# Expert matrices kept on chip and copied per tile by a register, with 128-row tiles in both tiled expert stages

## The edit

In both tiled stages SyncE now loads the matrices of all 8 experts (and in x1 the 8 output biases) once, without waiting for the routing. For each tile VectorE and ScalarE each read the expert number into a register of their own; VectorE copies the input matrices (1024 columns in x0, 514 with the biases in x1) from that store into one of 4 buffers, and ScalarE copies the output matrix (512 columns). Two of the buffers lie in the room of the normalised rows. The copies of the first three tiles come ahead of the tile loop, the copy for tile i+3 inside step i. Stage x1 has 128-row tiles, 39 of them instead of 23. VectorE adds the output bias straight from the store. Apart from that, in all three routers one of the products that make `in_tile` (5 in x0, 2 in x1 and x2) goes from VectorE to ScalarE, as a scaling by a per-partition number.

```diff
         iota(self.tile_iota[:], [[1, self.NH]])
-        iota(self.parts[:, 0, :], [[0, KT]], up=1)
+        iota(self.partition[:], [[0, 1]], up=1)
         iota(self.parts[:, 1, :], [[0, K], [1, NT]])
...
         pe.wait_ge(self.tile_ready, 1)
+        pe.wait_ge(self.partition_ready, 1)
         per = KT // self.LO_CHUNKS
...
         a.copy(self.by_expert[b % 2][:], self.p_by_expert).then_inc(self.by_expert_ready, 1)
+
+    def scalar_partition(self, a):
+        a.wait_ge(self.consts, 1)
+        a.wait_ge(self.hit_ready, 1)
+        a.activation(self.in_tile[:, :, 0, :], self.hit[:], ACT.Copy, scale=self.partition[:, 0:1]).then_inc(self.partition_ready, 1)
 
...
         v.tensor_tensor(self.hit[:], bc(self.tile_iota[:], per_slot), self.hi[:].unsqueeze(2).broadcast_to(per_slot), ALU.is_equal)
-        v.drain()
-        for i in range(self.NV):
+        v.drain().then_inc(self.hit_ready, 1)
+        for i in range(1, self.NV):
             v.tensor_tensor(self.in_tile[:, :, i, :], self.hit[:], self.parts[:, i, :].unsqueeze(2).broadcast_to(per_slot), ALU.mult)
...
     NX = 8 // TB
-    NW = 5 if gated else 4
-    WCOLS = wts.shape[2]
+    NW = 4
+    NE, WCOLS = wts.shape[0], wts.shape[2]
     W2 = WCOLS - DC * D
     with ExitStack() as ctx, Signals(nc) as signals:
         sb = lambda n, shape, dt=F32: ctx.enter_context(nc.sbuf_tensor(f"{name}_{n}", shape, dt))
         sem = lambda n: signals(f"{name}_{n}")
-        wbuf = [sb(f"w{p}", [P, WCOLS]) for p in range(NW + gated)]
-        w1 = [w[:, 0:DC * D].rearrange("p (c n) -> p c n", c=DC) for w in wbuf]
-        w3 = [w[:, DC * D:2 * DC * D].rearrange("p (c n) -> p c n", c=DC) for w in wbuf]
-        w2 = [w[:, W2:WCOLS].rearrange("p (c n) -> p c n", c=DC) for w in wbuf]
-        SHARED, SHARED_AT = NW, (0, 1, 2, 3, 6)
-        bo = [sb(f"bo{p}", [P, D]) for p in range(NW)] if not gated else None
+        weights = sb("weights", [P, NE, WCOLS])
+        SHARED_AT = (0, 1, 2, 3, 6)
+        shared = weights[:, NE - 1, :]
+        shared_1, shared_3, shared_2 = (shared[:, at:at + DC * D].rearrange("p (c n) -> p c n", c=DC)
+                                        for at in (0, DC * D, W2))
+        bo = sb("bo", [P, E, D]) if not gated else None
         xin = [sb(f"xin{p}", [P, TB, D]) for p in range(NX)]
...
         router = Router(nc, ctx, sh, signals, name + "r", kind, gate, bias, attn, rows, router_banks, gated, tile)
+        room = router.xn[:].rearrange("p t d -> p (t d)")
+        wbuf = [room[:, p * WCOLS:(p + 1) * WCOLS] for p in range(2)] + [sb(f"w{p}", [P, WCOLS])[:] for p in range(2, NW)]
+        w1 = [w[:, 0:DC * D].rearrange("p (c n) -> p c n", c=DC) for w in wbuf]
+        w3 = [w[:, DC * D:2 * DC * D].rearrange("p (c n) -> p c n", c=DC) for w in wbuf]
+        w2 = [w[:, W2:WCOLS].rearrange("p (c n) -> p c n", c=DC) for w in wbuf]
         x_in = [sem(f"x_in{p}") for p in range(NX)]
-        w_in, w2_in = ([sem(f"{n}{p}") for p in range(NW)] for n in ("w_in", "w2_in"))
+        w_in, w_ready, w2_ready = sem("w_in"), sem("w_ready"), sem("w2_ready")
         stored = [sem(f"stored{p}") for p in range(2)]
         ws_in, sg_s, g_s, u_s, h_s, o_s, y_s = (sem(n) for n in ("ws_in", "sg_s", "g_s", "u_s", "h_s", "o_s", "y_s"))
         scaled, turned, xT_ready, g_ready, u_ready, sg_ready, h_ready, o_ready, y_ready = (
             sem(n) for n in ("scaled", "turned", "xT_ready", "g_ready", "u_ready", "sg_ready", "h_ready", "o_ready", "y_ready"))
-        W2_DMAS = 1 if gated else 2
+        W_DMAS = E + (not gated)
+
+        def expert_of(engine, i):
+            return engine.value_load(sh.tile_expert[0:1, i:i + 1], min_val=0, max_val=E - 1)
+
+        def part(e, at, end):
+            return weights[:, ds(e, 1), at:end].rearrange("p a n -> p (a n)")
+
         with nc.Block() as block:
             @block.sync
             def _(sp):
                 router.sync(sp)
                 if gated:
-                    sp.dma_start(wbuf[SHARED][:], wts[E, :, :]).then_inc(ws_in, 16)
+                    sp.dma_start(weights[:, E, :], wts[E, :, :]).then_inc(ws_in, 16)
                 loads = load_attention(sp, *attn, router.attn_cleared, router.attn_in)
-                sp.wait_ge(router.experts_ready, 1)
-                for i in range(N):
-                    p = i % NW
-                    e = sp.value_load(sh.tile_expert[0:1, i:i + 1], min_val=0, max_val=E - 1)
-                    matrices = wts[ds(e, 1), :, :].rearrange("a p n -> (a p) n")
-                    if i >= NW:
-                        sp.wait_ge(u_ready if gated else h_ready, i - NW + 1)
-                    sp.dma_start(wbuf[p][:, 0:W2], matrices[:, 0:W2]).then_inc(w_in[p], 16)
-                    if i >= NW:
-                        sp.wait_ge(o_ready, i - NW + 1)
-                    sp.dma_start(wbuf[p][:, W2:WCOLS], matrices[:, W2:WCOLS]).then_inc(w2_in[p], 16)
-                    if not gated:
-                        if i >= NW:
-                            sp.wait_ge(y_ready, i - NW + 1)
-                        sp.dma_start(bo[p][:], b_out[ds(e, 1), :].rearrange("a n -> (a n)").partition_broadcast(P)
-                                     ).then_inc(w2_in[p], 16)
+                for e in range(E):
+                    sp.dma_start(weights[:, e, :], wts[e, :, :]).then_inc(w_in, 16)
+                if not gated:
+                    sp.dma_start(bo[:].rearrange("p e n -> p (e n)"), b_out.rearrange("e n -> (e n)").partition_broadcast(P)
+                                 ).then_inc(w_in, 16)
                 sp.wait_ge(router.attn_in, 16 * loads)
...
                     for c in range(DC):
-                        last = project(pe, p_g[0][:, c, :], w1[SHARED], router.xT[b], c * P)
+                        last = project(pe, p_g[0][:, c, :], shared_1, router.xT[b], c * P)
                     last.then_inc(g_s, 1)
 
                 def shared_up(b):
                     if b >= 1:
                         pe.wait_ge(h_s, b)
                     for c in range(DC):
-                        last = project(pe, p_u[0][:, c, :], w3[SHARED], router.xT[b], c * P)
+                        last = project(pe, p_u[0][:, c, :], shared_3, router.xT[b], c * P)
                     last.then_inc(u_s, 1)
...
                     pe.wait_ge(xT_ready, i + 1)
-                    pe.wait_ge(w_in[i % NW], 16 * (i // NW + 1))
+                    pe.wait_ge(w_ready, i + 1)
                     if gated and i == 0:
...
                             shared_y(b - 1)
+                        if b == 3:
+                            router.scalar_partition(a)
                     shared_y(B - 1)
+                else:
+                    router.scalar_partition(a)
+
+                def second_matrix(i):
+                    if i == 0:
+                        a.wait_ge(router.experts_ready, 1)
+                        a.wait_ge(router.xn_stored, 16 * B)
+                        a.wait_ge(w_in, 16 * W_DMAS)
+                    e = expert_of(a, i)
+                    if i >= NW:
+                        a.wait_ge(o_ready, i - NW + 1)
+                    a.copy(wbuf[i % NW][:, W2:WCOLS], part(e, W2, WCOLS)).then_inc(w2_ready, 1)
 
...
 
+                for i in range(NW - 1):
+                    second_matrix(i)
                 copy_turned(0)
...
                         hidden(i + 1)
+                    if i + NW - 1 < N:
+                        second_matrix(i + NW - 1)
                     if i >= 1:
...
                 router.vector_source(v)
+
+                def matrices(i):
+                    if i == 0:
+                        v.wait_ge(router.experts_ready, 1)
+                        v.wait_ge(router.xn_stored, 16 * B)
+                        v.wait_ge(w_in, 16 * W_DMAS)
+                    e = expert_of(v, i)
+                    if i >= NW:
+                        v.wait_ge(u_ready if gated else h_ready, i - NW + 1)
+                    v.tensor_copy(wbuf[i % NW][:, 0:W2], part(e, 0, W2)).then_inc(w_ready, 1)
+                    return e
 
...
                         shared_hidden(b)
+                tile_expert = {i: matrices(i) for i in range(NW - 1)}
+                if gated:
                     for i in range(3):
...
                             product(i + 1)
+                    if i + NW - 1 < N:
+                        tile_expert[i + NW - 1] = matrices(i + NW - 1)
                     v.wait_ge(o_ready, i + 1)
                     if i >= 2:
                         v.wait_ge(stored[p], 16 * (i // 2))
                     if gated:
                         v.tensor_copy(y[p][:], p_o[p][:, 0:TB, :]).then_inc(y_ready, 1)
                     else:
-                        v.tensor_tensor(y[p][:], p_o[p][:, 0:TB, :], bc(bo[i % NW][:], [P, TB, D]), ALU.add).then_inc(y_ready, 1)
+                        v.tensor_tensor(y[p][:], p_o[p][:, 0:TB, :], bo[:, ds(tile_expert.pop(i), 1), :], ALU.add).then_inc(y_ready, 1)
 
...
                 router.scalar_soft(a)
```

(13 more changed lines are left out.)

## What the kernel has to compute

```python
def _L0_ffn_ref(x, gate_w, w1, w2, w3, sw1, sw2, sw3, expert_bias):
    scores = jax.nn.sigmoid((xf @ gate_w.T).astype(jnp.float32))
    _, sel = jax.lax.top_k(scores + expert_bias[None, :], TOP_K)
    ...
    routed = (routed.astype(jnp.float32) * scores_sorted[:, None]).astype(x.dtype)
    for e in range(NUM_EXPERTS):
        m = (expert_ids == e)[:, None]
        h = jax.nn.silu(routed @ w1[e].T) * (routed @ w3[e].T)
        out_r = out_r + jnp.where(m, h @ w2[e].T, jnp.zeros((), routed.dtype))
    shared = jax.nn.silu(xf @ sw1.T) * (xf @ sw3.T) @ sw2.T
    ...

def _moe(x, router_w, w_in, b_in, w_out, b_out):          # layer 1
    probs = jax.nn.softmax(x2 @ router_w, axis=-1)
    top_p, top_e = jax.lax.top_k(probs, K)
    ...
    for e in range(E):
        m = (se == e)[:, None]
        h = h + jnp.where(m, jax.nn.gelu(xd @ w_in[e] + b_in[e]), 0.0)
    for e in range(E):
        m = (se == e)[:, None]
        y = y + jnp.where(m, h @ w_out[e] + b_out[e], 0.0)
    ...
```

## Where the time went without the edit

| what | value |
|---|---|
| time, median of 3 runs | 1953.98 us (1952.02 to 1958.73) |
| the profiled execution | 1950.83 us, its span 1948.8 us |
| PE busy | 1558.2 us (80%), 9528 instructions |
| DVE busy | 1116.2 us (57%) |
| ACT busy | 745.0 us (38%) |
| POOL busy | 384.9 us (20%) |
| mean granted TensorE clock | 0.925 of full |
| read from HBM | 105.79 MB, mean 67 GB/s over the span |
| loads of expert matrices for tiles of x0 and x1, of 512, 256 and 257 KB | 39, 62 and 23 |

### Its profile

How to read it: one execution, slowest core, us unless ns; L and a number is a source line. 1 busy time by engine, 2 the same in 40 slices (tenths; PEclk the granted TensorE clock), 3 DMA queues, 4 the chain that set the end, 5 groups by cost and what they waited for, 6 DMA issues and landing times. The chain is left out here.

```text
span 1948.8 us, 28764 instructions
## 1 busy us (share of the span) xinstructions
PE 1558.2 (80%) x9528; PEld 1234.1 (63%) x9530; DVE 1116.2 (57%) x3144; ACT 745.0 (38%) x2092; POOL 384.9 (20%) x501
## 2 busy tenths in 40 slices
PE   2889978998798787659597997499999687888365
PEld 1777856897686555348476795388787465555232
DVE  4778746232675777531255555433333377888596
ACT  0223322222112999313132443132332037899243
POOL 4000021431530000144362001220000281111000
PEclk9999989999899999869799999699999889999698
DMA  4000021895110000259410004133231230000001
GB/s 130 1 0 0 0 81 44 288 356 190 35 32 1 2 2 2 69 166 295 132 52 4 1 1 155 41 103 88 77 106 35 71 108 1 1 2 1 1 0 43
DMA packets 75987, 132.25 MB, mean 68 GB/s; under 512 B 17456, under 2 KB 46384, under 8 KB 73808
## 3 DMA queue, kind: packets, MB, share of 16 engines
q1 hardware_dynamic: 43904, 76.84, 12.1%
q0 software_dynamic: 11376, 31.08, 5.6%
q10 hardware_dynamic: 20576, 22.68, 3.3%
HBM read 105.79 MB, written 24.77 MB: 67 GB/s over the span
## 5 line engine op out<-in xcount | busy, mean ns | idle before, releaser
L2701 PE MATMUL x_bank<-x_xT,x_wf 128*128 128x320 f32 x512 | 141.2, 437 | 1.4 <-ACT x_xT L2723 1.4
L2712 PE MATMUL x_bank<-x_wp,x_hT 128*128 128x256 f32 x640 | 140.3, 380 | 1.1 <-DVE x_hT L2764 1.1
L2712 PEld LDWEIGHTS x_bank<-x_wp,x_hT 128*128 128x128 f32 x640 | 120.9, 190 | 19.1 <-DVE x_hT L2764 3.0
L2065 ACT ACTIVATE a_pr<-a_pr,a_negmax 128x256 f32<-128x256 f32 x256 | 127.1, 502 | 8.5 <-POOL a_negmax L1910 4.9
L2701 PEld LDWEIGHTS x_bank<-x_xT,x_wf 128*128 128x128 f32 x512 | 98.3, 192 | 42.3 <-ACT x_xT L2723 1.8
L2738 ACT ACTIVATE x_r<-x_bank 128x320 f32<-128x320 f32 x128 | 56.0, 438 | 174.6 <-PE x_bank L2701 174.6
L115 PE MATMUL x_bank<-x_xT,x_w 128*128 128x128 f32 (+1 forms) x808 | 121.3, 301 | 0.5 <-ACT x_xT L1035 0.5
L2764 DVE TENSOR_TENSOR x_hT<-x_r 128x320 f32<-128x320 f32 x128 | 63.0, 492 | 95.5 <-ACT x_r L2738 95.5
L2477 ACT ACTIVATE a_pr<-a_pr,a_negmax 128x128 f32<-128x128 f32 (+1 forms) x256 | 113.4, 449 | 5.5 <-DVEq L2570 2.3
L115 PEld LDWEIGHTS x_bank<-x_xT,x_w 128*128 128x128 f32 x808 | 107.2, 193 | 4.8 <-ACT x_xT L1035 0.7
L123 PE MATMUL x_bank<-x_w,x_hT 128*128 128x256 f32 x404 | 100.6, 385 | 7.6 <-DVE x_hT L1079 7.6
(11 more groups left out here) (598 smaller groups left out, 3584.9 us busy)
## 6 DMA issues: line engine op xcount, KB each, us to landing
x_w<-L_ffn_experts SPq DMA_DIRECT2D x39, 512.0 KB, 5.8
x_w<-L_ffn_experts SPq DMA_DIRECT2D x62, 256.0 KB, 5.0
x_wf<-L_ffn_c_fc SPq DMA_DIRECT2D x8, 1024.0 KB, 6.0
x_wp<-L_ffn_c_proj SPq DMA_DIRECT2D x8, 1024.0 KB, 4.8
x_w<-L_ffn_experts SPq DMA_DIRECT2D x23, 257.0 KB, 4.9
slot_results<-x_y ACTq DMA_DIRECT2D x23, 256.0 KB, 5.0
slot_results<-x_y ACTq DMA_DIRECT2D x8, 640.0 KB, 6.6
slot_results<-x_y ACTq DMA_DIRECT2D x39, 128.0 KB, 5.2
```

Source lines behind the costliest of these rows:

```text
L2065: a.activation(pr[n % 2][:, r, t, :], pr[n % 2][:, r, t, :], ACT.Exp, bias=negmax[n % 2][:, r, t:t + 1], accum_out=rsum[b % 2][:, t, h:h + 1])
L2701: last = pe.matmul(p_g[n % GB], wf[p][:, c, f * P:(f + 1) * P], xT[p][:, c, half * HALF:(half + 1) * HALF], start=(c == 0), stop=(c == DC ...
L2712: last = pe.matmul(p_o[t % 2], hT[:, f, t * P:(t + 1) * P], wp[p][:, f, :], start=(f == 0), stop=(f == FC - 1))
```

## Expected

TensorE was taken to bound the tile loops (39.91 of 40 us busy in x0, 20.00 of 20 in x1). Terms 8 + 5 + 2 + 2.5 + 0.5 = 18 less, from 1954 to 1936 us, 8 times in 10 between 1924 and 1953.

## Measured

The kernel now needs 1.3% less time.

The kernel takes 1928.18 us (median of 4 runs, 1927.84 to 1930.57) against 1953.0 us (median of 4 runs, 1948.2 to 1958.73): 24.8 us less, a ratio of 0.9874 with an interval of 0.9846 to 0.9903. The profiled execution has a span of 1926.1 us against 1948.8. PE is busy 1548.3 us, DVE 1154.4, ACT 799.9; 70.65 MB are read from HBM instead of 105.79.

What follows compares the result with a forecast made beforehand.

Steps and rivals of the forecast that it cites:

- x1, loop and last tile: Stage x1's tile loop: pitch 2.05 us, 80 us for 39 tiles against 88 for 23, 8 saved; shorter last tile, 2 off.
- the feared case: x1 loop: register read and copies don't overlap on ScalarE, pitch 2.6 us, loop 101 us, kernel 1957; slower given 0.08.
- x1, start: Start of x1: second tile's rows came 3.1 us late behind matrix loads; smaller gathers and no loads take 5 us off.
- Both named reasons: Start of x1: smaller gathers and no matrix loads, together 5 us off.
- Routing in x1 and x2: Routers: one of two products of 3.29 us together leaves VectorE, 1.5 us off in x1 and 1 in x2.
- the shared expert would cover the product in x0: x0 routing: TensorE's shared expert covers the product moved off VectorE, so no saving was counted there.
- the mis-sized term: Stage x0: 2.5 us added by copies, 3 given back by fewer late rows and quicker stores; 0.5 in the sum.
- Entry to the tiles: x0 before its tiles: three matrix copies of 1.1 us ahead of the scaling, three ScalarE copies behind; 2.5 us added.
- Loop: x0 tile loop: stays TensorE's, VectorE rising from 1.0 to 2.1 us of 2.9; fewer late rows, quicker stores return 3.
- The forecast's opening claim: Tile loops of x0 and x1: TensorE sets the end, so most of the traffic removed is not on the path.

## Looking back

### Why the prediction was right, and where it was off

Forecast were 1936 us, 18 less, in a range of 1924 to 1953; measured were 1928.2, 24.8 less than the 1953.0 of before. The main cause, worth 11.1 of the 24.8 us, is what the forecast named: in stage x1 tiles of 128 rows have less padding (39 x 128 = 4,992 rows through TensorE instead of 23 x 256 = 5,888), and the matrices on chip let TensorE profit from it. That loop, from its first tile product to its last result, went from 90.6 to 79.5 us. With the store on chip but 256-row tiles it took 91.5 us and the kernel 1946.66; with 128-row tiles but a load of the matrices from HBM for each tile the loop took 114.6 us and the kernel 1970.15, TensorE being busy 15.00 of 20 us with the DMA engines full. Neither half gives the 11 us.

- **x1, loop and last tile: 8 + 2 forecast, 11.1 + 0.7 measured.** The time from one tile to the next was put at 2.05 us, in case ScalarE's register read was not hidden; it was 1.96, hardly more than the 1.9 us estimated for TensorE alone. ScalarE was busy 15.37 of 20 us, 1.5 us a tile where 1.6 had been estimated, so the feared case, ScalarE needing 2.6 us a tile and the kernel 1957 us, did not come.
- **x1, start: 5 forecast, 6.1 measured.** From the row sources to the first tile product it took 5.7 us instead of 11.8. Both named reasons took part: with 256-row tiles and the matrices on chip it took 8.6 us, with 128-row tiles and a load for each tile 7.9. Each alone brings 3.2 and 3.9 us.
- **Routing in x1 and x2, with one of two products moved to ScalarE: 1.5 + 1 forecast, 2.0 + 1.1 measured.** With only that product put back on VectorE, the two stretches were 1.3 and 1.4 us longer; the rest of x1's gain goes with its shorter slot table (39 columns for 46), which alone, in the kernel with small tiles and loads per tile, brought 0.5 us. That the shared expert would cover the product in x0 did not hold: put back, it made the first tile of x0 0.8 us later.
- **x0: 0.5 forecast, 3.8 measured (2.0 to 3.8 over the traces); this is the mis-sized term.** It had two parts, and both were off in the kernel's favour.
  - *Entry to the tiles: 2.5 us added by forecast, 1.6 measured.* From the last product of the shared expert to the first tile product it took 5.2 us instead of 2.9, which is +2.3; the routing ahead was about 0.6 us shorter. The nearness is partly luck. A matrix copy took 0.69 us, not the 1.1 worked out from the scaling's rows, but 0.47 and 0.43 us of idle time ahead of the first two copies were not in the sum, nor was about 1.0 us by which the first scaling was held beside an addition on GpSimd (1.36 us instead of 0.34, and much the same in all three traces with the store on chip).
  - *Loop: 3 us less by forecast, 5.4 measured between the two traces, 3.6 and 4.2 against two other traces with the old loop.* The forecast read TensorE as busy 39.91 of 40 us, from one stretch; in the next 40 us of the same loop it was busy 37.64. TensorE waited 11 times for scaled rows. With four result buffers instead of two in x0, and the HBM traffic left as it was, the loop fell to the same 111.8 us and the kernel from 1953.7 to 1944.8 us. So what the traffic cost in x0 was the landing time of a store (5.4 us, and 1.9 when the traffic is gone): with two buffers it held VectorE, which then scaled the next rows late.

The forecast's opening claim, that most of the traffic is off the path, held in x1: at a DMA share of 0.97 or 0.44 the 256-row tiles ran at the same 104 TensorE records in 20 us. In x0 the traffic was on the path for 3.6 to 5.4 us, through the stores and not through the matrices.

The stretches named here add up to 24.8 us (11.1 + 0.7 + 6.1 + 2.0 + 1.1 + 3.8); the spans of the two traces differ by 22.7 and the medians by 24.8. Two traces of the unchanged kernel differ by 7.1 us (1948.8 and 1955.9), most of it outside the changed stages, so the agreement of the sum with the medians to the tenth is chance.

### What to carry to other kernels

Small tiles pay when the operand that each of them needs is on chip already: price a tile size by TensorE's rows and by the bytes per tile together, since the second can turn an 11 us gain into a 24 us loss. Full DMA engines beside a full TensorE are no proof that traffic costs time, nor that it costs nothing: look at what waits for a completion. A wait for a store to land, on an engine that also prepares the next tile, is cured by two more buffers as well as by less traffic. And read a loop over its whole length before calling an engine full: one stretch of 40 us can hide the waits of the next.

### What the runs showed of the hardware

GpSimd can hold VectorE. In one trace of the kernel before, a VectorE copy of 256 float32 columns within SBUF took 7.96 us instead of 0.29, ending 0.15 us after GpSimd's 6.94 us fill. In the six other traces the same fill held a scaling of 2 columns for 3.4 to 4.3 us. In the kernel after, the first of three scalings of 256 columns, begun while GpSimd added 512 columns for 1.40 us, took 1.36 us where the usual one takes 0.34. The Trainium skill, "SBUF — State Buffer", section "Who interferes with whom", says that a VectorE instruction in a two-port mode and a GpSimd instruction exclude each other for the whole length of one; by that rule, the traces agree. Why the copy was held although it began 0.51 us ahead of the first fill, no run here shows. With the copy caught, the attention stage up to the next router took 325.7 us; in the six other traces it took 319.6 to 322.3.

The float32 copy within SBUF was quicker than scaling rows suggested: 0.69 us for 1024 columns and 0.43 for 514, so 0.51 ns for each further column. The Trainium skill, "VectorE: DVE Perf Modes", section "The perf-mode tier table (the rule you actually need)", lists a float32 copy in SBUF at twice the base rate and float32 products of two tensors at the base rate; this kernel's product of two tensors, one of them in PSUM, of 256 columns took 0.42 us and of 512 columns 0.69, so 1.05 ns a column, and the traces agree. The idle time ahead of most matrix copies, in which the register read stands, was 0.31 to 0.36 us on VectorE in x1, and TensorE stayed busy 20.00 of 20 us in that loop.
